# A recurrence in two pieces per step: semaphore waits moved into instructions, pieces cut 4 + 4 instead of 5 + 3

**Profiler page.** One profiled execution on the slowest core, in us unless ns is written; L12 is line 12 of the kernel. 1 busy time (PEld: TensorE's weight loads), 2 busy tenths in 40 slices (PEclk: granted clock), 3 DMA queues, 4 the chain that ended last, 5 costly groups with the idle time before them and its releaser, 6 DMA issues.

```text
span 4703.5 us, 204941 instructions; the slowest of 8 cores (4687.3 to 4703.5 us)
## 1 busy us (share of the span) xinstructions
PE 4166.0 (89%) x79334; PEld 2548.7 (54%) x79334; DVE 3116.5 (66%) x16681; ACT 1368.3 (29%) x2306; POOL 823.1 (18%) x1264
## 2 busy tenths in 40 slices
PE   5757777799998989898999999999999999989896
PEld 1234454565555555565656565656565656555554
DVE  1358877767677767676677677767767677767760
ACT  1042046441414141414233241414141414121213
POOL 1211013221203030202121111112121212010202
PEclk9879999999999999999999999999999999999998
DMA  7323347523231314141323222232222232313135
GB/s 216 112 68 123 114 146 199 141 63 90 75 100 66 110 55 121 43 121 54 108 68 97 78 84 92 74 101 66 81 86 83 81 90 70 97 59 108 52 114 162
DMA packets 227371, 454.81 MB, mean 97 GB/s; under 512 B 55664, under 2 KB 56304, under 8 KB 223280
## 3 DMA queue, kind: packets, MB, share of 16 engines
q1 hardware_dynamic: 221312, 416.14, 29.0%
q0 software_dynamic: 5104, 25.55, 1.9%
HBM read 407.56 MB, written 33.55 MB: 94 GB/s over the span
## 4 chain that ended last, share of the span: by engine, by line
PE 67%; DVE 14%; issue 7%; DVEq 3%; ACT 1%; ACTq 1%; DMA 0%; POOL 0%; POOLq 0%; SPq 0%
PE ps_sc L1015 42%; PE ps_f L1117 10%; PE ps_p L1142 10%; DVE s_tp L762 7%; DVE uv_st L765 4%; DVEq L763 2%; PE ps_f L1041 2%; DVE h L715 2%; PE ps_f L1122 1%; PE ps_sc L1171 1%; ACTq L866 0%; DVEq L755 0%; DVEq L769 0%; DVE s_cst L758 0%; PE ps_f L1129 0%
## 5 line engine op out<-in xcount | busy, mean ns | idle before, releaser
L1015 PE MATMUL ps_sc<-wrT,uv_st 128*2 128x256 bf16 x65504 | 2190.9, 273 | 270.7 <-DVE uv_st L765 215.7
L1015 PEld LDWEIGHTS ps_sc<-wrT,uv_st 128*2 128x2 bf16 x65504 | 1418.0, 84 | 1082.3 <-issue 882.1
L762 DVE STREAM_TRANSPOSE s_tp<-ps_sc 128x160 f32<-128x160 f32 x4094 | 1262.1, 308 | 543.2 <-PE ps_sc L1015 538.7
L765 DVE TENSOR_TENSOR_SCAN uv_st<-s_tp,s_cst 128x10 bf16<-128x10 f32 x8188 | 1067.6, 172 | 320.3 <-issue 24.6
L1117 PE MATMUL ps_f<-actT,wring 128*128 128x256 bf16 x4096 | 586.2, 274 | 0.5
L1142 PE MATMUL ps_p<-wring,h 128*128 128x512 bf16 x2048 | 525.2, 381 | 1.2 <-DMA wring<-wqpr_h 1.0
L754 DVE TENSOR_TENSOR ps_sc<-uv_st,ps_sc 128x32 f32<-128x32 bf16 x2047 | 399.8, 195 | 183.9 <-issue 12.3
L954 ACT ACTIVATE h<-ps_f,bfc_fm,vecs 128x256 bf16<-128x256 f32 x512 | 288.7, 564 | 786.3 <-PE ps_f L1122 786.0
L758 DVE TENSOR_TENSOR s_cst<-ps_sc,uv_st 128x32 f32<-128x32 f32 x2047 | 393.2, 192 | 161.5 <-issue 10.8
L1117 PEld LDWEIGHTS ps_f<-actT,wring 128*128 128x128 bf16 x4096 | 364.4, 98 | 148.8 <-issue 110.8
L1171 PE MATMUL ps_sc<-wrT,wgT 128*128 128x192 bf16 x3066 | 340.1, 247 | 91.9 <-DVE s_cst L758 87.1
(11 more groups left out here) (184 smaller groups left out, 2305.7 us busy)
## 6 DMA issues: line engine op xcount, KB each, us to landing
wring<-wqfc_h SPq DMA_DIRECT2D x512, 256.0 KB, 2.7
wring<-wqpr_h SPq DMA_DIRECT2D x512, 256.0 KB, 2.7
h<-W_fc SPq DMA_DIRECT2D x64, 512.0 KB, 3.8
h<-W_proj SPq DMA_DIRECT2D x64, 512.0 KB, 3.9
wmodf<-wmod POOLq DMA_DIRECT2D x24, 1024.0 KB, 7.3
xg<-x SPq DMA_DIRECT2D x32, 512.0 KB, 5.8
x<-x SPq DMA_DIRECT2D x32, 512.0 KB, 6.9
out<-x SPq DMA_DIRECT2D x32, 512.0 KB, 2.9
```

The lines of the kernel that those rows point to most:

```text
L762: ve.transpose(s_tp[:, 16 + 32 * k0:16 + 32 * k1], ps_sc[:, o + 32 * k0:o + 32 * k1])
L765: ve.tensor_tensor_scan(uv_st[:, cur + 16 * g + 2 * k0:cur + 16 * g + 2 * k1], s_tp[:, g + 32 * k0:g + 32 * k1 - 15:16], s_cst[:, 16 * g + ...
L1015: mm = te.matmul(ps_sc[32 * j:32 * j + 2, o:o + 256], uv_st[:, yk:yk + 17:16], wrT[:, k * D + 256 * j:k * D + 256 * (j + 1)], start=(k == ...
```

**Starting point.**

- median of 3 runs: 4711.02 us (4710.23 to 4723.77)
- profiled execution, slowest core: 4703.5 us span
- all cores of it: 4687.3 to 4703.5 us
- TensorE matmul busy: 4166.0 us, 89%
- TensorE weight load busy: 2548.7 us, 54%
- VectorE busy: 3116.5 us, 66%
- ScalarE / GpSimd busy: 1368.3 us, 29% / 823.1 us, 18%
- mean granted TensorE clock, slowest core: 0.982
- chain that ended last: PE 67%, DVE 14%, issue 7%, DVEq 3%

**Task.**

```python
h = _layernorm(x) * (1 + ca) + sa
z = sigmoid(einsum('bld,ed->ble', h, Wg) + bg)
def step(h, inp):                 # x_t, z_t: one position of all sequences
    x_t, z_t = inp
    error = x_t - (h @ Wr.T + br)
    h_new = decay_factor * h + one_minus * (z_t * error)
    return (h_new, h_new)
_, ys = scan(step, h0, ...)       # 2048 steps, D = 1024
x = x + ga * (layernorm(ys) @ Wo.T + bo)
h = _layernorm(x) * (1 + cb) + sb
x = x + gb * ffn(h)               # 1024 -> 4096 -> 1024, GELU
```

**Modification.**

`KA` goes from 5 to 4, so each step's transposes are 128 and 128 columns wide (before: 160 and 96), its scans 8 and 8 elements (10 and 6), and the second wait of TensorE stands ahead of the fifth group of four matmuls, not the sixth. Three waits per step (one of VectorE, two of TensorE) are no longer instructions of their own but are carried by the transpose and by the two matmuls that follow them.

```diff
-KA = 5
+KA = 4
...
         ve.tensor_tensor(s_cst[:], ps_sc[:, dp + 32:dp + 64], uv_st[:, cur:cur + 32],
                          op=ALU.add).then_inc(s_cs, 1)
-        ve.wait_ge(s_mm, t)
         for k0, k1, sem in ((0, KA, s_ya), (KA, KC, s_y)):
-            ve.transpose(s_tp[:, 16 + 32 * k0:16 + 32 * k1], ps_sc[:, o + 32 * k0:o + 32 * k1])
+            tp = ve.transpose(s_tp[:, 16 + 32 * k0:16 + 32 * k1], ps_sc[:, o + 32 * k0:o + 32 * k1])
+            if k0 == 0:
+                tp._wait_ge(s_mm, t)
             ve.drain()
...
         for k in range(KC):
-            if k == 0:
-                te.wait_ge(s_ya, 2 * t)
-            if k == KA:
-                te.wait_ge(s_y, 2 * t)
             yk = prev + 2 * k + 1
             for j in range(4):
                 mm = te.matmul(ps_sc[32 * j:32 * j + 2, o:o + 256], uv_st[:, yk:yk + 17:16],
                                wrT[:, k * D + 256 * j:k * D + 256 * (j + 1)],
                                start=(k == 0), stop=(k == KC - 1), skip_group_check=True)
+                if k == 0 and j == 0:
+                    mm._wait_ge(s_ya, 2 * t)
+                if k == KA and j == 0:
+                    mm._wait_ge(s_y, 2 * t)
                 if k == KC - 1 and j == 3:
                     mm.then_inc(s_mm, 1)
```

**After the run.** Faster: a run takes 3.4% less time than it did.

| | before | after |
|---|---|---|
| median of five runs | 4718.44 us (4710.23 to 4727.35) | 4550.08 us (4544.57 to 4769.54) |
| ratio after / before | | 0.9657, 95% interval 0.9618 to 0.9696 |
| profiled execution, core 1 | 4687.3 us | 4550.3 us |
| instructions in the trace of core 1 | 204,941 | 198,800 |

In some executions the cores of one die have a lower granted clock and take longer (in the profiled one after, core 4 with 4581.8 us at 0.970 against 0.981 on core 1); the ratios leave the slow executions out, and what follows compares core 1 with core 1. Core 1 was the shortest of the eight before (4687.3 to 4703.5 us), so its own gain of 137 us is less than that of the kernel. The 6,141 instructions fewer are the three waits of the 2,047 steps.

What follows compares the result with a forecast made beforehand. The recurrence, a 2.00 us loop through two engines per step, was taken to bound the kernel; 2.00 + 0.11 - 0.03 - 0.09 = 1.99 us or a little less, 0 to 40 us off in all: 4,690 us, range 4,600 to 4,785.

Steps and rivals of the forecast that it cites:

- The loop as the limit: Each recurrence step: one loop through two engines, 2.00 us; other TensorE work fits into the gap, so only this counts.
- The first piece 0.04 us shorter: Transposes on the loop: 128 columns take about 0.31 us where 160 take 0.35, so 0.04 us off.
- The second piece becomes the limit: State matmuls behind the second piece go from 12 to 16: about 0.11 us more, against at most some 0.03 slack.
- What the waits save: Two waits on the loop carried: 0.04 to 0.05 us saved at VectorE, about as much out of TensorE's 0.14.
- The chances: Whole kernel: 0.47 faster, 0.15 within 0.3%, 0.38 slower.
- The strongest way to the other side: Carried wait saves 0.02 us once, later second piece costs 0.08: 0.05 us a step, about 4,800 us; slower given 0.38.

**Why the kernel got faster, and why the prediction was wrong.**

**The main cause.** The kernel is bound by a loop between TensorE and VectorE, walked 2,047 times, and a wait that is an instruction of its own delays whoever comes behind it. With the waits carried by the matmuls and transposes themselves, the loop lost 0.16 us a step: in kernels that differ only in their waits (all with the equal split), the step took 2.063 us with none carried, 1.991 with VectorE's, 1.975 with TensorE's two, 1.902 with all. That is 0.072 + 0.088 us. The equal split gave nothing: alone it made the kernel slower, 4844 us (ratio 1.027), and with the split back at five and three and the waits left carried the steps took 1.835 us in place of 1.902.

**The loop as the limit: right, but only before.** The forecast read that other TensorE work fits into the gap and only the loop counts. Before, all kinds of steps had the same 1.99 us, so it did. After, the loop is so short that in feed-forward TensorE itself is full: 1.956 and 1.946 us where steps with little else take 1.902. Leaving out a fourth of the four large matmuls there (and two of nine in the first layer) brought those steps to 1.90 as well. The 108 steps with a gate unit are at 1.956 us too, and stayed there when only the feed-forward work was cut. The loop's gain of 0.09 is thus about half lost in these steps: 648 times 0.054 us and 487 times 0.044, near 56 us. The forecast had not set TensorE's own work against the new length of the loop.

**The first piece 0.04 us shorter: right, and worth nothing.** The transpose went from 0.35 to 0.32 us, and the first piece is done 0.641 us after it began, where it was 0.679. But the first piece no longer binds.

**The second piece becomes the limit: right.** It foresaw four more matmuls behind the second piece, 0.11 us, less about 0.03 of slack. With standalone waits the equal split costs 2.063 - 1.993 = 0.070 us. In the trace a group of four begins 0.109 us behind the one before it, and before the change the way through the second piece added up to 1.953 us, 0.040 less than through the first; 0.109 - 0.040 is 0.069. In the timeline after, the 32 weight loads come as 16, a pause of 0.23 us that ends with the second scans, and 16.

**What the waits save: wrong, and this term made most of the error.** Of the two waits on the loop, one per engine, it was put at 0.09 us in all, 0.04 to 0.05 for each; it measured 0.160. So the second piece's cost of 0.070 us was not nearly cancelled but outweighed about twice over. The parts of a step with only a spare group, medians in us worked out from the traces, show where the time went; the way goes through the first piece where the pieces are cut 5+3, and through the second where they are cut 4+4:

| part of the loop | 5+3, none carried (before) | 4+4, none | 4+4, all (the change) | 5+3, all |
|---|---|---|---|---|
| first transpose begins, to the end of the piece's last scan | 0.679 | 1.186 | 1.185 | 0.682 |
| to TensorE's weight load | 0.116 | 0.115 | 0.053 | 0.052 |
| to its matmul | 0.031 | 0.031 | 0.002 | 0.002 |
| to the start of the last state matmul | 0.774 | 0.337 | 0.337 | 0.774 |
| its time as shown | 0.273 | 0.273 | 0.273 | 0.273 |
| to the next first transpose | 0.120 | 0.121 | 0.052 | 0.053 |
| sum | 1.993 | 2.063 | 1.902 | 1.836 |

VectorE's wait costs 0.069 us in the last part, TensorE's 0.062 in front of the weight load and 0.029 more between load and matmul. The records of the waits in the trace of the kernel before (duration ns, least/median/most) are only a part of that:

```profile
L760 DVEq EVENT_SEMAPHORE  x2047: 21/21/21, 312.8 to 4575.6; - x187
L1012 PEldq EVENT_SEMAPHORE  x2047: 51/51/51, 311.0 to 4574.9; - x187
```

At VectorE the transpose starts 0.046 us behind the end of the wait's record, and 0.021 + 0.046 is nearly the whole price; I had read 0.02 + 0.04 there and took only 0.04 to 0.05 of it. At TensorE the load starts 0.025 us behind the record of 0.051; these 0.076 us and the later matmul are more than the price of 0.091, since the record begins 0.040 us behind the scans, and a load with a carried wait needs 0.053 from there. I had not read TensorE's record and guessed. The Trainium skill, "Perfetto Trace Analysis", section "Per-engine timelines", says in its timeline of a sequencer-only instruction that the sequencer turns to the next instruction only after this one was executed. The trace agrees: the next instruction starts 0.046 us (VectorE) and 0.025 us (TensorE) after the record of the wait has ended. Why a matmul behind a standalone wait follows its load by 0.031 us and not 0.002 is open.

In sum, 0.091 us less (1.993 to 1.902) in each of the 1,855 steady steps would be 169 us on core 1; 56 of them are lost where TensorE is full, which leaves 113.

**Which of TensorE's waits.** Only the second of its two, in front of the fifth group of matmuls: with that one put back as an instruction and all others carried, the step took 1.992 us, as with both put back (1.991). With the equal split the loop goes through the second piece, so a saving at the first wait is slack.

**A part that nobody forecast.** On core 1 the recurrence got 143 us shorter, of which 113 us is the steady length of steps and 36 us that fewer or shorter steps ran over it (50 to 55 us on cores 0, 2 and 3). Single stops of TensorE in the midst of its matmuls, with nothing to wait for, make up some of it. The waits table before, core 1, 800 to 4200 us (total us, times, longest us):

```profile
PE ps_sc L1015 <- issue: 18.5, 20, 2.3
```

and after:

```profile
PE ps_sc L1012 <- issue: 3.0, 3, 1.6
```

On cores with a granted clock of 0.98, kernels in which TensorE's first wait is an instruction had 90 to 111 us of such excess over the medians, those in which it is carried 48 to 71 us; in one pair, 97.8 and 52.1 us, that wait is the only difference. Why it matters is open; no run took the cause apart. So 113 of the 143 us are explained by the loop and TensorE's own work, and the rest goes with the first wait but is not explained.

**The chances.** That the kernel would be faster was given 0.47, about an even chance, with a gain of 0 to 40 us; it gained about 165. The strongest way to the other side, "a carried wait saves only the 0.02 us of the wait instruction", put the step 0.05 us above that of the kernel before; the change came out 0.09 us below it. With no wait carried at all the equal split does cost time, 0.070 us a step and 4844 us.

**What to carry to other kernels.**

Where a chain between two engines is walked thousands of times, carry each wait in the instruction behind it where it lies on the chain. Its price is read from what ends the wait to the start of the work behind it (here 0.121 against 0.052 us at VectorE, 0.147 against 0.055 at TensorE's matmul), not from the record of the wait alone (0.021 and 0.051 us). Change one thing at a time: the split and the waits came together, and the faster whole hid that the split cost 0.067 us in each loop-bound step. And set the new length of the loop against the filling work of each stage: an engine that fitted into the old gap may not fit into the new one.

**What the runs showed of the hardware.**

- With the wait carried by the matmul, its weight load and the matmul itself start in the same 0.01 us (2293.05 and 2293.05), 0.05 us after the scans' end; behind a standalone wait the load came 0.11 us and the matmul 0.14 us after it (2502.79 and 2502.82 after 2502.68).
- The savings of the carried waits on the two engines add up: 0.072 + 0.088 against 0.161 us for both together.
- TensorE, with 32 state matmuls and four matmuls of 512 columns a step, is full at 1.946 us. In one such step after the change, the filling matmuls start 0.20 us behind the start of the last state matmul (2026.50; the state matmuls' modelled end 2026.57 less 0.27).
- TensorE stopped in the midst of a run of ready matmuls for up to 2.3 us. The longest such piece of the chain before, core 1, is

```profile
2173.88 2.04 issue
```

and on the page before, one of the two queues of instructions moved packets of 16 KB (646 packets, 10.58 MB; the other 309 packets, 2.53 MB). The Trainium skill, "Runtime: NRT & Kernel Launch", section "Instruction fetch mechanics", says that instructions are refilled in 16 KiB blocks, and that this is mostly hidden. The size agrees; that these stops are such a refill is not shown by any run here.
